# Four slots for the gathered rows of a first graph convolution, and one load of the sort moved one step down SyncE's queue

## The chip, the cores and the metric

The kernel runs on one core of a Trainium2 chip. The metric is the device time of one launch in microseconds (us), as the median of several runs.

## What is computed

The reference is a stack of four residual graph layers over 25000 edges and 50000 nodes with 128 features, each on `relu(layernorm(x))`. Only the first layer's first half, and the order of the edges, matter here:

```python
def _sage_conv(x, src, dst, Wl, Wr, b, n_nodes):
    msgs = x[src]
    agg = jax.ops.segment_sum(msgs, dst, num_segments=n_nodes)
    cnt = jax.ops.segment_sum(jnp.ones((src.shape[0],), x.dtype), dst, num_segments=n_nodes)
    agg = agg / jnp.maximum(cnt, 1.0)[:, None]
    return agg @ Wl + x @ Wr + b

h = jnp.maximum(_layernorm(x, axis=-1), 0.0)
x = x + _L0_gnn_ref(h, edge_index, ...)   # _sage_conv, relu, _sage_conv
```

Three more layers follow, with edge weights, edge messages and an attention over the edges. They are the same before and after.

## The kernel before

Edges are padded to 49 groups of 512 (`NG = 49`, `ROWS = 512`, `J = 4` tiles of 128), nodes to 98 blocks of 512, so that two node blocks go with each group. The kernel is a sequence of phases with a barrier between them. Each phase has five engine programs written by hand. Each program is a `ring_loop`: a list of stages `(lag, function)`. Step `u` of the loop calls each stage in the order of the list, for group `u - lag`. The slot `s` is the group's number modulo the count of slots, and `k` counts the earlier uses of that slot. The order of instructions on an engine, and of transfers in SyncE's queue, is therefore just this order of stages. Between the engines stand semaphores alone.

**The sort** (`sort_edges`) gives each edge its row in an order by destination, and scatters the edge rows (768 bytes each) there. Per group SyncE loads the keys, spread over all partitions (`sort_key_row`, L551), and the edge rows (`sort_edge_in`, L555), and copies 512 KB of `x` into `x_table` (L560). VectorE searches the keys for repeats (L499, L503, semaphore `dup_done`) and picks each edge's place (L443, L625). ScalarE turns the place into an integer (L642). GpSimd scatters the rows in four indirect transfers (L579, semaphore `placed`). All buffers have two slots. On VectorE the order within a step is encode(g), pick(g-1), repeats(g). SyncE's step is one stage, `load`, followed by the copy:

```python
if not first:
    sp.wait_ge(r_q["dup_done"], g - 1)
sp.dma_start(key_row[:, s, :], ...).then_inc(row_landed[s], 16)
if not first:
    sp.wait_ge(placed[s], 16 * J * k)
sp.dma_start(edge_in[:, s, :, :], ...).then_inc(edges_landed[s], 16)
```

After the last group SyncE waits for the copies and then stores four columns per node into `x_table` (L566). The phase ends when that has landed.

**The first convolution** (`first_convolution`, tiles named `c1_...`, which the profile shows as `c_...`) runs per group as follows. ScalarE writes the row numbers (`index`, L946, L948). GpSimd gathers source rows into `c_xs` and destination rows into `c_xd`, in four transfers each (L233). SyncE loads the mask and two node blocks (L831, L835). VectorE measures all of these rows (L752), and after ScalarE's square root computes scale and shift (`factors`, L912 to L918) and normalises the destination rows (L767). ScalarE normalises the source and node rows (L761). TensorE turns them (L225). VectorE scans the source rows over the edges (L903), ScalarE takes the other turned rows from their banks (L969, L974), and TensorE multiplies: eight products for the edges (L1017, L1019), then eight for the nodes (L1033). Each fp32 product is two records in the profile. VectorE adds the bias (`evict`, L884, L890), and SyncE stores the results (L845, L848) and the gathered destination rows (`x_dst`, L840, semaphore `x_stored`).

The order within a step is, on VectorE, measure(g), evict(g-2), factors(g), normalise(g), scan(g-1). On ScalarE it is save(g), root(g), normalise(g), copy_turned(g-1), index(g+2). On TensorE it is multiply(g-2), then turn(g-1). SyncE issues load(g+1), which waits for scan(g-1), then store_x(g), then store_y(g-3). GpSimd gathers group g once group g-2 is normalised and its `x_dst` store has landed.

Of the kernel before, what the change touches and what calls it, by code (L numbers as in the profile page):

```python
# [8 lines left out]
U32 = mybir.dt.uint32  # L9
ALU = mybir.AluOpType  # L10
# [3 lines left out]
P = 128  # L14
D = 128
J = 4
# [58 lines left out]
def gnn_kernel(nc, ins, out, n_nodes, n_edges):  # L75
# [11 lines left out]
    with ExitStack() as ctx:  # L87
# [9 lines left out]
        def sem2(name):  # L97
            return [sem(f"{name}_{n}") for n in range(2)]
# [118 lines left out]
        def means(stats):  # L217
            return stats.rearrange("p n (t c) -> p (n t) c", c=3)[:, :, 1]
# [294 lines left out]
        def sort_edges():  # L513
# [15 lines left out]
            with ExitStack() as phase:  # L529
# [15 lines left out]
                with nc.Block() as block:  # L545
                    @block.sync
                    def _(sp):
                        def load(g, k, s, first):
                            if not first:
                                sp.wait_ge(r_q["dup_done"], g - 1)  # L550
                            sp.dma_start(key_row[:, s, :], ins["dst_rows"][bass.ds(g, 1), :].rearrange("a e -> (a e)")  # L551
                                         .partition_broadcast(P)).then_inc(row_landed[s], 16)
                            if not first:
                                sp.wait_ge(placed[s], 16 * J * k)
                            sp.dma_start(edge_in[:, s, :, :], ins["edge_rows"][bass.ds(g * ROWS, ROWS), :]  # L555
                                         .rearrange("(a p) c -> p a c", p=P)).then_inc(edges_landed[s], 16)

                        def copy_x(g, k, s, first):
                            n = NODES // NG
                            sp.dma_start(x_table[bass.ds(g * n, n), 0:D], ins["x"][bass.ds(g * n, n), :]  # L560
                                         ).then_inc(copied, 16)
                        ring_loop(sp, NG, 2, [(0, load), (0, copy_x)])
                        sp.wait_ge(copied, 16 * NG)
                        sp.wait_ge(nodes_vec, 7)
                        sp.wait_ge(nodes_zero, 1)
                        sp.dma_start(x_table[:, D:XT_W].rearrange("(l h) c -> h l c", h=HI), node_cols[:, :, :]  # L566
                                     ).then_inc(nodes_stored, 16)
                        sp.wait_ge(nodes_stored, 16)
# [203 lines left out]
        def first_convolution():  # L772


            idx_ready = sem("c1_idx_ready")
            got_src = sem2("c1_got_src")
            got_dst = sem2("c1_got_dst")
            mask_landed = sem2("c1_mask_landed")
            x_landed = sem4("c1_x_landed")
            stats_done = sem("c1_stats_done")  # L780
# [14 lines left out]
            node_mm = sem2("c1_node_mm")  # L795
            y_done = sem("c1_y_done")
            node_done = sem2("c1_node_done")
            x_stored = sem2("c1_x_stored")
            y_stored = sem2("c1_y_stored")
            node_stored = sem4("c1_node_stored")  # L800
            vec = sem("c1_vec")
# [1 line left out]
            with ExitStack() as phase:  # L803
                def tile(name, shape, dt=F32):
                    return phase.enter_context(nc.sbuf_tensor("c1_" + name, shape, dt))
                idx_a = tile("idx_a", [P, 2, J], U32)
                idx_b = tile("idx_b", [P, 2, J], U32)
                xs = tile("xs", [P, 2, J, XT_W])
                xd = tile("xd", [P, 2, J, XT_W])
                mask = tile("mask", [P, 2, ROWS], BF16)  # L810
                xn = tile("xn", [P, 4, J, D])
                stats = tile("stats", [P, 2, 8, 6])
# [12 lines left out]
                with nc.Block() as block:  # L825
                    @block.sync
                    def _(sp):
# [15 lines left out]
                        def store_y(g, k, s, first):  # L843
                            sp.wait_ge(y_done, g + 1)
                            sp.dma_start(block_rows(y1_table, g), y[:, s, :]).then_inc(y_stored[s], 16)  # L845
                            for n in range(2):
                                sp.wait_ge(node_done[n], g + 1)
                                sp.dma_start(block_rows(y1_table, 2 * g + n, EDGES), yn[:, 2 * s + n, :]  # L848
                                             ).then_inc(node_stored[2 * s + n], 16)
                        ring_loop(sp, NG, 2, [(1, load), (2, store_x), (5, store_y)])  # L850
                        all_landed(sp, x_stored, NG)
                        all_landed(sp, y_stored, NG)
                        all_landed(sp, node_stored, NB)
# [1 line left out]
                    @block.gpsimd  # L855
                    def _(pool):
                        def fetch(g, k, s, first):
                            wait_on_pool(pool, idx_ready, g + 1)
                            if not first:
                                wait_on_pool(pool, src_normed, g - 1)  # L860
                                wait_on_pool(pool, dst_normed, g - 1)
                                wait_on_pool(pool, saved, g - 1)
                                wait_on_pool(pool, x_stored[s], 16 * k)
                            gather(pool, xs, idx_a, s, x_table, got_src[s])
                            gather(pool, xd, idx_b, s, x_table, got_dst[s])
                        ring_loop(pool, NG, 2, [(1, fetch)])

                    @block.vector
                    def _(dve):
                        def measure(g, k, s, first):  # L870
                            dve.wait_ge(got_src[s], 16 * J * (k + 1))
                            measure_rows(dve, stats[:, s], xs[:, s], 0)
                            dve.wait_ge(got_dst[s], 16 * J * (k + 1))
                            measure_rows(dve, stats[:, s], xd[:, s], 2)
                            for n in range(2):
                                dve.wait_ge(x_landed[2 * s + n], 16 * (k + 1))
                                last = measure_rows(dve, stats[:, s], xn[:, 2 * s + n], 4 + 2 * n)
                            last.then_inc(stats_done, 1)

                        def evict(g, k, s, first):  # L880
# [23 lines left out]
                                                   ALU.add).then_inc(scanned, 1)  # L904

                        def factors(g, k, s, first):
                            dve.wait_ge(std_ready, g + 1)
                            if not first:
# [3 lines left out]
                            dve.reciprocal(scale[:, s, :], std[:, s, :]).then_inc(scale_done, 1)  # L912
                            dve.wait_ge(scale_done, 2 * g + 1)

                            dve.tensor_tensor(scale[:, s, 0:J], scale[:, s, 0:J], xd[:, s, :, D + 1], ALU.mult
                                              ).then_inc(scale_done, 1)
                            dve.wait_ge(scale_done, 2 * g + 2)
                            dve.scalar_tensor_tensor(shift[:, s, :], means(stats[:, s]), -1.0, scale[:, s, :], ALU.mult,  # L918
                                                     ALU.mult).then_inc(shift_ready, 1)

                        def normalise(g, k, s, first):
                            dve.wait_ge(shift_ready, g + 1)
                            if not first:
                                dve.wait_ge(dst_turned, g - 1)
                            norm_apply_dve(dve, hd[:, s], xd[:, s], scale[:, s, J:2 * J], shift[:, s, J:2 * J]
                                           ).then_inc(dst_normed, 1)
# [14 lines left out]
                    def _(act):  # L941
# [33 lines left out]
                                               ).then_inc(node_copied[n], 1)  # L975

                        def normalise(g, k, s, first):
                            act.wait_ge(shift_ready, g + 1)
                            if not first:
                                act.wait_ge(src_turned, g - 1)  # L980
                            norm_apply(act, hs[:, s], xs[:, s], scale[:, s, 0:J], shift[:, s, 0:J]
                                       ).then_inc(src_normed, 1)
                            if not first:
                                for n in range(2):
                                    act.wait_ge(node_turned[n], g - 1)
                            for n in range(2):
                                c = slice((2 + n) * J, (3 + n) * J)
                                last = norm_apply(act, hn[:, 2 * s + n], xn[:, 2 * s + n], scale[:, s, c],
                                                  shift[:, s, c])
                            last.then_inc(node_normed, 1)  # L990
                        ring_loop(act, NG, 2, [(2, save), (2, root), (2, normalise), (3, copy_turned), (0, index)])

                    @block.tensor
                    def _(pe):
# [15 lines left out]
                        def multiply(g, k, s, first):  # L1010
# [1590 lines left out]
```

## Time and profile before

| | us |
|---|---|
| median of 3 runs | 4337.65 |
| lowest, highest | 4325.62, 4339.34 |
| the profiled execution | 4324.42 |
| its span | 4322.7 |

Busy share of the span: VectorE 66%, TensorE 64%, GpSimd 58%, ScalarE 41%. The profile gives busy time per engine, a chain of waits, groups of instructions by source line, DMA issues, and a timeline. POOL is GpSimd, DVE is VectorE, ACT is ScalarE, PE is TensorE (PEld its weight loads), SPq is SyncE's queue of DMA issues. "Idle before" is time in which the engine waited, with what ended it.

### The profile page before, as it was taken

How to read it: one execution, taken by the hardware profiler on the slowest of the kernel's cores; microseconds unless marked ns; L12 is line 12 of the kernel's file. 1: busy time of each engine (PE TensorE's matmuls, PEld its weight loads, DVE VectorE, ACT ScalarE, POOL GpSimd, SP SyncE). 2: the span in 40 equal slices, each digit the busy share in tenths (PEclk: the TensorE clock that was granted, in tenths of full speed). 3: DMA queues.
4: the chain of work that ended last, by engine and by line, in shares of the span. 5: the costliest groups of instructions: out<-in, count | busy, mean ns of one | idle time of the engine just before them, and what ended most of it. 6: DMA issues, size and time to landing. Idle time of an engine off the chain costs nothing. (4 is left out here: it accounts for less than half of the span.)

```text
span 4322.7 us, 61944 instructions
## 1 busy us (share of the span) xinstructions
PE 2749.3 (64%) x13162; PEld 2155.4 (50%) x13162; DVE 2859.9 (66%) x7109; ACT 1788.9 (41%) x4372; POOL 2522.4 (58%) x2374
## 2 busy tenths in 40 slices
PE   4666315555556777767777747878757777772365
PEld 1333115555556777745555535555545555552344
DVE  7767415555556999957787758888845555555654
ACT  0444224554544666557777743333333333331000
POOL 0555325555546888757777746777745545552477
PEclk9888657777777888878888868888879888886555
DMA  1677995555556999947767755666623333333464
GB/s 36 178 195 197 130 56 152 163 152 162 154 171 227 347 342 347 342 161 257 248 238 253 249 174 177 202 192 201 190 91 98 95 95 96 95 94 46 123 171 139
DMA packets 710264, 760.30 MB, mean 176 GB/s; under 512 B 235944, under 2 KB 456030, under 8 KB 710188
## 3 DMA queue, kind: packets, MB, share of 16 engines
q1 hardware_dynamic: 615884, 608.96, 48.3%
q0 software_dynamic: 69056, 150.30, 11.5%
q10 hardware_dynamic: 25248, 0.20, 0.6%
q8 instruction: 26, 0.43, 0.0%
q14 instruction: 50, 0.41, 0.0%
HBM read 428.11 MB, written 356.75 MB: 182 GB/s over the span
## 5 line engine op out<-in xcount | busy, mean ns | idle before, releaser
L233 POOL DMA_INDIRECT l_hs<-h_table,l_idx x392 | 403.7, 1030 | 279.3 <-PE bank L225 107.7
L233 POOL DMA_INDIRECT c_xs<-x_table,c_idx_a x196 | 185.1, 945 | 353.8 <-DMA x_dst<-c_xd 187.6
L233 POOL DMA_INDIRECT sc_xs<-x_table,sc_idx x196 | 201.6, 1029 | 300.2 <-issue 280.3
L1017 PE MATMUL bank<-w_L_gnn_W1l,c_sums 128*128 128x128 f32 x392 | 135.3, 447 | 304.6 <-ACT c_hd_t L969 212.1
L579 POOL DMA_INDIRECT sorted_edges<-sort_edge_in,sort_place_u x196 | 204.9, 1045 | 197.8 <-ACT sort_place_u L642 150.2
L2486 POOL DMA_INDIRECT out<-l_o,l_row x196 | 206.7, 1054 | 167.5 <-DVE l_o L2529 109.3
L471 PE MATMUL bank<-sc_table,sc_hi_turned 128*128 128x392 f32 x392 | 183.9, 599 | 143.8 <-DVE sc_picked_cols L443 143.8
L1017 PEld LDWEIGHTS bank<-w_L_gnn_W1l,c_sums 128*128 128x128 f32 x392 | 109.7, 328 | 315.5 <-issue 315.1
L1822 POOL DMA_INDIRECT out<-l_ot,l_out_idx x196 | 220.7, 1126 | 68.5 <-issue 58.2
L233 POOL DMA_INDIRECT c_ys<-y_table,c_idx x196 | 201.9, 1030 | 89.2 <-issue 48.2
L752 DVE BATCH_NORM_STATS2 c_stats<-c_xd 128x6 f32<-128x256 f32 x98 | 37.4, 424 | 298.6 <-DMA c_xd<-x_table,c_idx_b 298.6
L2089 POOL DMA_INDIRECT by_source<-sc_line,sc_place_u x196 | 190.8, 973 | 73.7 <-issue 58.8
L1700 DVE TENSOR_TENSOR_SCAN sc_hd_t<-sc_mask,sc_end_cols,bank 128x512 f32<-128x512 bf16 x49 | 62.7, 1280 | 242.9 <-PE bank L225 242.9
L233 POOL DMA_INDIRECT c_xd<-x_table,c_idx_b x196 | 185.4, 946 | 59.7 <-issue 59.7
L1300 PE MATMUL bank<-w_L_gnn_W2l,c_sums 128*128 128x128 f32 x392 | 133.8, 436 | 127.6 <-DVE c_sums L1177 127.6
L1978 PE MATMUL bank<-w,l_hd_t 128*128 128x128 f32 x392 | 136.1, 443 | 106.9 <-DVE l_sums L1848 106.9
L1033 PE MATMUL bank<-w,l_hn_t 128*128 128x128 f32 x784 | 117.2, 297 | 126.7 <-DVE l_x L1527 126.7
L471 PEld LDWEIGHTS bank<-sc_table,sc_hi_turned 128*128 128x128 f32 x392 | 77.7, 220 | 209.7 <-DVE sc_picked_cols L443 186.7
L471 PE MATMUL bank<-sort_table,sort_hi_turned 128*128 128x392 f32 x392 | 178.2, 609 | 2.4
L1918 ACT ACTIVATE l_hs_t<-bank 128x512 f32<-128x512 f32 x49 | 29.3, 597 | 359.8 <-PE bank L225 359.8
L1300 PEld LDWEIGHTS bank<-w_L_gnn_W2l,c_sums 128*128 128x128 f32 x392 | 108.5, 325 | 138.9 <-DVE c_sums L1177 77.3
L761 ACT ACTIVATE l_hn<-l_xn,l_shift,l_scale 128x128 f32<-128x128 f32 x392 | 156.1, 480 | 51.5 <-DVE l_shift L1511 51.5
(342 smaller groups left out, 9634.9 us busy)
## 6 DMA issues: line engine op xcount, KB each, us to landing
c_xn<-x SPq DMA_DIRECT2D x196, 256.0 KB, 5.1
x_table<-l_x SPq DMA_DIRECT2D x147, 256.0 KB, 4.2
x_table<-x SPq DMA_DIRECT2D x49, 512.0 KB, 6.3
y_table<-c_yn SPq DMA_DIRECT2D x98, 256.0 KB, 4.8
c_yn<-y_table SPq DMA_DIRECT2D x98, 256.0 KB, 5.7
h_table<-c_hn SPq DMA_DIRECT2D x98, 256.0 KB, 6.8
x_bare<-c_xhn SPq DMA_DIRECT2D x98, 256.0 KB, 6.8
l_xn<-x_bare SPq DMA_DIRECT2D x98, 256.0 KB, 2.8
```

The costliest lines, as they stand in the source:

```text
L233: pool.indirect_dma_start(into[:, s, j, :], None, table_ap, bass.IndirectOffsetOnAxis(ap=idx[:, s, j:j + 1], axis=0)).then_inc(done, 16)
L471: pe.matmul(row_banks[a % n][:, 0:LO], t["hi_turned"][:, s, a * P:(a + 1) * P], t["table"][:, s, :], start=True, stop=True).then_inc(q["ro ...
L579: pool.indirect_dma_start(sorted_edges, bass.IndirectOffsetOnAxis(ap=place_u[:, s, a:a + 1], axis=0), edge_in[:, s, a, :], None).then_inc( ...
L761: last = act.activation(into[:, j, :], x[:, j, 0:D], ACT.Relu, bias=shift[:, j:j + 1], scale=scale[:, j:j + 1])
L1017: pe.matmul(o, in_order(sums[:, s, :], j), weights["L0_gnn_W1l"][:, :], start=True, stop=False)
L1033: last = pe.matmul(bank[:, j * D:(j + 1) * D], left[:, j * P:(j + 1) * P], right, start=True, stop=True)
L1300: pe.matmul(o, in_order(sums[:, s, :], j), weights["L0_gnn_W2l"][:, :], start=True, stop=False)
L1700: return dve.tensor_tensor_scan(into[:, ::-1], mask[:, 1:ROWS + 1][:, ::-1], bank[:, ::-1], e["cols"][:, bass.ds(g, 1)], ALU.mult, ALU.max)
L1822: pool.indirect_dma_start(out, bass.IndirectOffsetOnAxis(ap=out_idx[:, s, j:j + 1], axis=0), ot[:, s, j, :], None).then_inc(written[s], 16)
L1978: pe.matmul(o, in_order(hd_t[:, s, :], j), w_2[:, 0, :], start=True, stop=False)
L2089: pool.indirect_dma_start(by_source, bass.IndirectOffsetOnAxis(ap=place_u[:, s, j:j + 1], axis=0), line[:, s, j, :], None).then_inc(placed ...
L2486: pool.indirect_dma_start(out, bass.IndirectOffsetOnAxis(ap=row[:, s, j:j + 1], axis=0), o[:, s % 2, j, :], None).then_inc(written[s % 2], 16)
```

## The change

In the sort, SyncE's one loading stage becomes two. The key load stays at lag 0, and the load of the edge rows moves to lag 1. In the first convolution the gathered rows, their row numbers and the semaphores of the gathers and of the `x_dst` store get four slots instead of two. All other tiles keep two, through `half` or `s % 2`. GpSimd's waits reach back to group g-4 instead of g-2. Lags on all engines except for GpSimd and the `index` stage grow by one, so that a group's rows can be fetched up to three groups ahead. In SyncE's list the store of `x_dst` now stands ahead of the load. The order of the other stages against each other is the same. The core of the diff:

```diff
@@ sort_edges, SyncE
-                        def load(g, k, s, first):
+                        def load_keys(g, k, s, first):
                             if not first:
                                 sp.wait_ge(r_q["dup_done"], g - 1)
                             sp.dma_start(key_row[:, s, :], ...
+
+                        def load_edges(g, k, s, first):
                             if not first:
                                 sp.wait_ge(placed[s], 16 * J * k)
...
-                        ring_loop(sp, NG, 2, [(0, load), (0, copy_x)])
+                        ring_loop(sp, NG, 2, [(0, load_keys), (1, load_edges), (0, copy_x)])
@@ first_convolution
-            got_src = sem2("c1_got_src")
-            got_dst = sem2("c1_got_dst")
+            got_src = sem4("c1_got_src")
+            got_dst = sem4("c1_got_dst")
...
-            x_stored = sem2("c1_x_stored")
+            x_stored = sem4("c1_x_stored")
...
-                idx_a = tile("idx_a", [P, 2, J], U32)
-                idx_b = tile("idx_b", [P, 2, J], U32)
-                xs = tile("xs", [P, 2, J, XT_W])
-                xd = tile("xd", [P, 2, J, XT_W])
+                idx_a = tile("idx_a", [P, 4, J], U32)
+                idx_b = tile("idx_b", [P, 4, J], U32)
+                xs = tile("xs", [P, 4, J, XT_W])
+                xd = tile("xd", [P, 4, J, XT_W])
...
-                        ring_loop(sp, NG, 2, [(1, load), (2, store_x), (5, store_y)])
+                        ring_loop(sp, NG, 4, [(3, store_x), (2, half(load)), (6, half(store_y))])
...
-                                wait_on_pool(pool, src_normed, g - 1)
-                                wait_on_pool(pool, dst_normed, g - 1)
-                                wait_on_pool(pool, saved, g - 1)
+                                wait_on_pool(pool, src_normed, g - 3)
+                                wait_on_pool(pool, dst_normed, g - 3)
+                                wait_on_pool(pool, saved, g - 3)
...
-                        ring_loop(pool, NG, 2, [(1, fetch)])
+                        ring_loop(pool, NG, 4, [(1, fetch)])
...
-                        ring_loop(dve, NG, 2, [(2, measure), (4, evict), (2, factors), (2, normalise), (3, scan)])
+                        ring_loop(dve, NG, 4, [(3, measure), (5, half(evict)), (3, factors), (3, normalise), (4, half(scan))])
...
-                        ring_loop(act, NG, 2, [(2, save), (2, root), (2, normalise), (3, copy_turned), (0, index)])
+                        ring_loop(act, NG, 4, [(3, save), (3, half(root)), (3, normalise), (4, half(copy_turned)), (0, index)])
...
-                        ring_loop(pe, NG, 2, [(4, multiply), (3, turn)])
+                        ring_loop(pe, NG, 4, [(5, half(multiply)), (4, half(turn))])
```

## Rows read from the trace of the kernel before

**Rows 1.** Busy time by engine, clock and DMA, sort and first convolution

```profile
core 0: us, PE busy (x) PEld busy (x) DVE busy (x) ACT busy (x) POOL busy (x), PEclk, DMA share, GB/s
...
110.00:500.00 390.00, 244.71 (x784) 127.23 (x784) 274.99 (x1078) 164.65 (x338) 203.11 (x195) 0.82 0.73 191
...
602.00:1320.00 718.00, 388.61 (x2352) 377.14 (x2352) 366.25 (x935) 348.31 (x1032) 371.47 (x393) 0.73 0.52 154
```

**Rows 2.** Waits, 600 to 1100 us: total, times, longest

```profile
DVE c_stats L752 <- DMA c_xd<-x_table,c_idx_b: 208.8, 35, 7.4
...
POOL c_xs L233 <- DMA x_dst<-c_xd: 134.9, 31, 6.1
```

**Rows 3.** Timeline of one period of the first convolution: start, duration, idle before

```profile
805.98 0.94 POOL L233 DMA_INDIRECT c_xs<-x_table,c_idx_a  x1 [1.55 <-DMA x_dst<-c_xd]
...
811.47 0.24 DVE L912 RECIPROCAL c_scale<-c_std 128x16 f32<-128x16 f32 x1
...
813.20 1.26 DVE L903 TENSOR_TENSOR_SCAN c_sums<-c_mask,c_sums,bank 128x512 f32<-128x512 bf16 x1
...
815.27 0.90 SPq L835 DMA_DIRECT2D c_xn<-x  x2
816.43 0.57 SPq L840 DMA_DIRECT2D x_dst<-c_xd  x1
816.86 0.57 ACT L969 ACTIVATE c_hd_t<-bank 128x512 f32<-128x512 f32 x1
...
817.53 0.81 PE L1017 MATMUL bank<-w_L_gnn_W1l,c_sums 128*128 128x128 f32 x2 [8.01 <-ACT c_hd_t L969]
...
821.18 3.15 PE L1033 MATMUL bank<-w_L_gnn_W1r,c_hn_t 128*128 128x128 f32 x16
...
821.75 0.94 POOL L233 DMA_INDIRECT c_xs<-x_table,c_idx_a  x1 [6.10 <-DMA x_dst<-c_xd]
...
824.98 0.24 DVE L912 RECIPROCAL c_scale<-c_std 128x16 f32<-128x16 f32 x1
```

**Rows 4.** Groups of instructions, 700 to 1300 us: busy, mean ns, idle before

```profile
L233 POOL DMA_INDIRECT c_xd<-x_table,c_idx_b x167 | 158.0, 946 | 50.9 <-issue 50.9
...
L1033 PE MATMUL bank<-w_L_gnn_W1r,c_hn_t 128*128 128x128 f32 x672 | 107.4, 327 | 0.0
```

**Rows 5.** Timeline: second and last of the 49 reciprocals of the first convolution

```profile
626.85 0.25 DVE L912 RECIPROCAL c_scale<-c_std 128x16 f32<-128x16 f32 x1 [0.38 <-ACT c_std L757]
...
1295.24 0.24 DVE L912 RECIPROCAL c_scale<-c_std 128x16 f32<-128x16 f32 x1
```

**Rows 6.** Waits in the sort, 200 to 500 us

```profile
DVE sort_key_cols L499 <- DMA sort_key_row<-dst_rows: 65.3, 37, 2.9
```

**Rows 7.** Timeline of one period of the sort

```profile
299.84 0.96 POOL L579 DMA_INDIRECT sorted_edges<-sort_edge_in,sort_place_u  x1 [4.15 <-ACT sort_place_u L642]
...
301.24 0.17 DVE L499 COPY sort_key_cols<-key_f 128x4 f32 x1 [2.62 <-DMA sort_key_row<-dst_rows]
...
306.92 0.16 DVE L625 SCALAR_TENSOR_TENSOR sort_place<-sort_picked_cols,dup 128x4 f32<-128x4 f32 x1
...
308.23 0.95 POOL L579 DMA_INDIRECT sorted_edges<-sort_edge_in,sort_place_u  x1 [2.92 <-ACT sort_place_u L642]
...
308.95 0.39 SPq L555 DMA_DIRECT2D sort_edge_in<-edge_rows  x1
...
310.71 0.35 SPq L551 DMA_DIRECT2D sort_key_row<-dst_rows  x1
```

**Rows 8.** DMA issues, 100 to 500 us: count, KB each, median us to landing

```profile
sort_edge_in<-edge_rows SPq DMA_DIRECT2D x48, 384.0 KB, 3.6
...
x_table<-sort_node_cols SPq DMA_DIRECT2D x1, 784.0 KB, 66.6
```

**Rows 9.** Timeline: scatters of the fourth and the last of 49 groups, node store

```profile
139.21 0.96 POOL L579 DMA_INDIRECT sorted_edges<-sort_edge_in,sort_place_u  x1 [5.17 <-ACT sort_place_u L642]
...
497.29 0.96 POOL L579 DMA_INDIRECT sorted_edges<-sort_edge_in,sort_place_u  x1 [2.05 <-ACT sort_place_u L642]
498.44 0.40 SPq L566 DMA_DIRECT2D x_table<-sort_node_cols  x1
```

More of the change, by code:

```diff
@@ L870, in measure @@
                         def measure(g, k, s, first):
+                            c = s % 2
                             dve.wait_ge(got_src[s], 16 * J * (k + 1))
-                            measure_rows(dve, stats[:, s], xs[:, s], 0)
+                            measure_rows(dve, stats[:, c], xs[:, s], 0)
                             dve.wait_ge(got_dst[s], 16 * J * (k + 1))
-                            measure_rows(dve, stats[:, s], xd[:, s], 2)
+                            measure_rows(dve, stats[:, c], xd[:, s], 2)
                             for n in range(2):
-                                dve.wait_ge(x_landed[2 * s + n], 16 * (k + 1))
-                                last = measure_rows(dve, stats[:, s], xn[:, 2 * s + n], 4 + 2 * n)
+                                dve.wait_ge(x_landed[2 * c + n], 16 * (2 * k + s // 2 + 1))
+                                last = measure_rows(dve, stats[:, c], xn[:, 2 * c + n], 4 + 2 * n)
                             last.then_inc(stats_done, 1)
@@ L906, in factors @@
                         def factors(g, k, s, first):
+                            c = s % 2
                             dve.wait_ge(std_ready, g + 1)
-                            if not first:
+                            if not (first and s < 2):
                                 dve.wait_ge(src_normed, g - 1)
@@ L911, in factors @@
                                 dve.wait_ge(node_normed, g - 1)
-                            dve.reciprocal(scale[:, s, :], std[:, s, :]).then_inc(scale_done, 1)
+                            dve.reciprocal(scale[:, c, :], std[:, c, :]).then_inc(scale_done, 1)
                             dve.wait_ge(scale_done, 2 * g + 1)
-                            dve.tensor_tensor(scale[:, s, 0:J], scale[:, s, 0:J], xd[:, s, :, D + 1], ALU.mult
+                            dve.tensor_tensor(scale[:, c, 0:J], scale[:, c, 0:J], xd[:, s, :, D + 1], ALU.mult
                                               ).then_inc(scale_done, 1)
                             dve.wait_ge(scale_done, 2 * g + 2)
-                            dve.scalar_tensor_tensor(shift[:, s, :], means(stats[:, s]), -1.0, scale[:, s, :], ALU.mult,
+                            dve.scalar_tensor_tensor(shift[:, c, :], means(stats[:, c]), -1.0, scale[:, c, :], ALU.mult,
                                                      ALU.mult).then_inc(shift_ready, 1)
                         def normalise(g, k, s, first):
+                            c = s % 2
                             dve.wait_ge(shift_ready, g + 1)
-                            if not first:
+                            if not (first and s < 2):
                                 dve.wait_ge(dst_turned, g - 1)
-                            norm_apply_dve(dve, hd[:, s], xd[:, s], scale[:, s, J:2 * J], shift[:, s, J:2 * J]
+                            norm_apply_dve(dve, hd[:, c], xd[:, s], scale[:, c, J:2 * J], shift[:, c, J:2 * J]
                                            ).then_inc(dst_normed, 1)
-                        ring_loop(dve, NG, 2, [(2, measure), (4, evict), (2, factors), (2, normalise), (3, scan)])
+                        ring_loop(dve, NG, 4, [(3, measure), (5, half(evict)), (3, factors), (3, normalise), (4, half(scan))])
                         dve.wait_ge(saved, NG)
@@ L977, in normalise @@
                         def normalise(g, k, s, first):
+                            h = s % 2
                             act.wait_ge(shift_ready, g + 1)
-                            if not first:
+                            if not (first and s < 2):
                                 act.wait_ge(src_turned, g - 1)
-                            norm_apply(act, hs[:, s], xs[:, s], scale[:, s, 0:J], shift[:, s, 0:J]
+                            norm_apply(act, hs[:, h], xs[:, s], scale[:, h, 0:J], shift[:, h, 0:J]
                                        ).then_inc(src_normed, 1)
-                            if not first:
+                            if not (first and s < 2):
                                 for n in range(2):
@@ L987, in normalise @@
                                 c = slice((2 + n) * J, (3 + n) * J)
-                                last = norm_apply(act, hn[:, 2 * s + n], xn[:, 2 * s + n], scale[:, s, c],
-                                                  shift[:, s, c])
+                                last = norm_apply(act, hn[:, 2 * h + n], xn[:, 2 * h + n], scale[:, h, c],
+                                                  shift[:, h, c])
                             last.then_inc(node_normed, 1)
-                        ring_loop(act, NG, 2, [(2, save), (2, root), (2, normalise), (3, copy_turned), (0, index)])
+                        ring_loop(act, NG, 4, [(3, save), (3, half(root)), (3, normalise), (4, half(copy_turned)), (0, index)])
                     @block.tensor
```

## Prediction

> **What bounds the kernel now.** I read the page for the stages, then busy time by stage, then for the two stages that change the waits and the timeline of one period. In both stages no engine is full: VectorE, the busiest in the sort, works 275 of 390 us, and GpSimd in the first convolution 371 of 718 us [rows 1]. So each stage goes at the pace of a loop of waits, and the reader is to look for the loop, not for the busy engine.
>
> First convolution. From the second reciprocal to the last are 47 periods in 1295.24 - 626.85 = 668.4 us, so 14.22 us each [rows 5]. VectorE waits for gathered rows, and GpSimd waits to gather until the store of `x_dst` has landed [rows 2]. One turn of that loop: gather g starts; its rows are measured; SyncE issues store_x(g) only behind load(g+1), that is behind scan(g-1); the store lands; the same slot is gathered again. In the row the scan starts at 813.20, the node loads go at 815.27, the store at 816.43, and GpSimd goes on at 821.75 after 6.10 us of idling [rows 3]. With two slots one turn is two periods. That is the loop which the change cuts.
>
> Sort. From the fourth group's scatter to the last are 45 periods in 497.29 - 139.21 = 358.1 us, so 7.96 us each [rows 9]. VectorE waits for the keys, 65.3 us over 37 groups, 1.76 us each [rows 6]. The keys of g+1 are issued behind the edge rows of g, and these wait for the scatter of g-2 to land. In the row the edge load is issued at 308.95 and the next keys at 310.71, behind it and the copy [rows 7].
>
> **The change in the first convolution.** Four slots release the gather of g from g-2. What limits GpSimd then is its own work: eight transfers at 0.946 us with 50.9/167 = 0.305 us of issue between them [rows 4], 10.0 us; I add 0.6 us for five waits at the head of a group (an estimate, twice the gap of one issue). So 10.6 us. But a second loop, which the change does not touch, closes in every single period. It is hidden now, because the gathers are a little later. I follow it in a period in which it decides [rows 3]:
> - factors(g) at 811.47 to ScalarE's copy of the turned rows at 816.86: 5.39 us. ScalarE must first normalise group g (twelve tiles).
> - to TensorE's first product at 817.53: 0.67.
> - edge products up to 821.18: 3.65.
> - node products: 3.15 here. On average 107.4 us over 42 groups of 16 records = 2.56 [rows 4].
> - from their end, 824.33, to factors(g+1) at 824.98: 0.65. VectorE adds the last bias, and evict(g-1) stands ahead of factors(g+1) in its order.
>
> The sum is 5.39 + 0.67 + 3.65 + 2.56 + 0.65 = 12.92 us. The row's own period is 13.51. The lags change, but the order of stages on VectorE, ScalarE and TensorE is the same, so the loop stays, and it is above GpSimd's 10.6. From the second reciprocal on (the first two groups had free slots already) 47 x (14.22 - 12.92) = 61 us are gained. The stall goes from "VectorE waits for gathered rows" to "VectorE waits for TensorE's node products".
>
> Its size hangs on TensorE's clock, on average 0.73 of full in this stage [rows 1]: the products come after an idle time of 8.01 us in the row [rows 3], and the granted clock moves between its two levels, 1.2 and 2.4 GHz. The 3.15 us of node products are the slow end; half of it, 1.58, the fast one. So this loop is 11.9 to 13.5 us with the edge products as they are. I take the mean of 42 groups, since the idle time ahead of the edge products stays at some 5 us (5.39 + 0.67 after factors, less the turning that is left). The Trainium skill, "TensorE: Matmul & The Clock Gate", section "HAM oscillation — how this bites in real kernels", says that a TensorE which stalls every round starts each round at the lower clock; the idle time in the row and the 0.73 agree. By it the 3.65 us of edge products remain.
>
> The other edits here cost nothing, with this cover. Store_x ahead of load: its wait (gather landed) is over long before scan(g-1), since a gather now starts after index(g), at the end of the step of g-3, and has nearly three periods; without that cover the load of node rows would stand behind a gather. Three such periods are 38.8 us, and the gather needs 10.6 us plus landing. Load(g+1) waits for scan(g-1) as before. The node rows go out 3.80 us after factors and must be measured before the edge products are done, 9.71 us after factors [rows 3]: 5.9 us of cover. The stores of y and the node results move up by at most the 1.16 us between the node loads and the `x_dst` store. ScalarE's index writes are the same. Unrolled code is longer, and the loop branches half as many.
>
> **The change in the sort.** SyncE's step becomes keys(i), edges(i-1), copy(i). Keys(i) stand behind edges(i-2) instead of edges(i-1), so they go one period, about 8 us, earlier, against 1.76 us of wait [rows 6]. Their other wait, `dup_done` of i-2, is a full period earlier as well. So the wait of VectorE goes. Edges(i-1) keep their own condition, the scatter of i-3, and go out at the same moment as before. All three transfers move against each other in one queue: edge rows now queue behind keys instead of ahead of them, but those keys are issued most of a period earlier.
>
> What binds next has two candidates. VectorE's own round: 301.24 to 307.08 is 5.84 us for repeats, encode and pick [rows 7]; subtracting 1.76 from 7.96 gives 6.2. The edge slots: from a scatter's start at 299.84 to the load into its slot at 308.95 is 9.11 us, landing takes 3.6 [rows 8], and GpSimd needs some 1.1 us after a releaser (306.92 + 0.16 to 308.23, of which ScalarE is part) [rows 7]. That is 13.8 us for two periods, 6.9 each. It is the later one. The DMA engines are busy at 0.73 [rows 1]; at 6.9 us per group it is 0.73 x 7.96/6.9 = 0.84, so landings get longer. No row shows by how much. From below it is nothing (6.9). If the two landings of the loop, 3.6 us and as an estimate as much again for the scatter, grow with the share (0.84/0.73 = 1.15), two periods get 7.2 x 0.15 = 1.1 us longer, 7.45 each. The far end is no gain, 7.96 (rival B). I take 7.15, between the two near ones. The gain is 45 x (7.96 - 7.15) = 36 us. The Trainium skill, "DMA: Bandwidth & Descriptors", section "Issuing engines are not separate DMA queues", speaks against the change: transfers of SyncE and GpSimd run on the same 16 engines and interleave, so an earlier key load takes room from a scatter. No run here shows it yet; by it alone landings grow and the 7.45 would hold.
>
> At the end of the stage the last edge load (released by the scatter of two groups back) and the copies are done some 4.8 us before the last scatter starts (two periods of 14.3 less 9.11 and 0.4), while now the node store goes 1.15 us after it [rows 9]. That store lands after 66.6 us [rows 8] and ends the stage, so up to 5.9 us more; with two groups of scatters beside it I count 4.
>
> **Sum.** 61 + 36 + 4 = 101 us. Against the profiled execution, 4324.4 (span 4322.7 and 1.7 around it), this is 4223. The median of the runs shown lies 13 us above the profiled one, the lowest 1 us above. I add 5: **4228 us**. No other phase is touched.
>
> **Rivals.**
> - A, TensorE's clock rises: with less idling it stays at its upper level through the edge products too. Then 3.65 becomes 1.83 and 2.56 becomes 1.58, the loop is 10.1 us, and GpSimd's 10.6 binds. The gain there is 47 x 3.6 = 170 us and the total 4119. Against it: the idle time of 5 us is left. Chance 6%.
> - B, the sort gains nothing: edges and scatters land later by what the keys come earlier, and 7.96 stays. For it: DMA at 0.73 and one queue for three transfers. Only the convolution gains: 4268. Chance 10%.
> - C, the compute loop is really at 13.5, the slow end, in all groups: 47 x 0.72 = 34 us instead of 61, total 4255. For it: the very period from which it is read has 13.51. Chance 12%.
> - D, the change does not do what it says in the convolution, since load(g) now queues behind store_x(g-1): node rows arrive late and take the place of the gathers as the wait. It decides from 5.9 us of delay on; then the convolution stays at 14.2 and the total is 4289. Chance 4%.
> - E, slower: the edge loads land late behind keys in the ring. It decides where edge and scatter landings grow by more than 2 x (7.96 - 6.9) = 2.1 us per two periods. Each us beyond costs 0.5 x 45 = 22 us, and it would take some 3 us more to eat the convolution's 61. At 5 us beyond, it would be 4228 + 40 + 110 = 4378. Against it: a landing now takes 3.6 in all. Chance 2%.
>
> **How the numbers follow.** My forecast holds 66%. Its own range, with 11.9 to 13.5 in the one stage and 6.9 to 7.45 in the other, from 4169 to 4269, is drawn in because both ends rarely meet: 4195 to 4262. The range over the cases takes in B and C and stops short of A, E and most of D: 4185 to 4280. A measurement of this kernel can tell 0.3%, 13 us. All cases but E, and mixtures that nearly cancel, are faster by more: faster 0.95, within 0.3% 0.03, slower 0.02.
>
> **What would show it.** In the convolution: reciprocals 12.9 us apart; no wait of GpSimd for `x_dst`; its idle time ended by the index writes instead; VectorE's wait for `c_xd` gone and that for the node products (L1033) in its place; GpSimd busy 58% of each period. In the sort: no wait for keys; 7.15 us between groups; GpSimd waiting for `sort_edge_in` in many groups; DMA share above 0.8; the node store issued before the last scatter. The prediction is wrong if reciprocals are over 13.5 us apart or under 11.9, or if the groups of the sort are still 7.9 apart.

## The result, and the profile after

| | before | after |
|---|---|---|
| median, us | 4338.49 (4325.62 to 4343.63) | 4240.35 (4234.88 to 4242.83) |
| span of the profiled execution | 4322.7 | 4239.7 |

Four runs of each on one chip. The ratio is 0.9776, 95% interval 0.9753 to 0.98: 98 us, 2.2% faster. A second comparison on another chip (below) gives 0.9792, 0.9769 to 0.9815. The forecast was 4228.

The first thing to read is busy time by stage: engine, clock, DMA share, GB/s. Lines of the source are now two to six higher (L912 is L916, L1033 is L1039).

```profile
core 0: us, PE busy (x) PEld busy (x) DVE busy (x) ACT busy (x) POOL busy (x), PEclk, DMA share, GB/s
110.00:470.00 360.00, 229.51 (x784) 118.58 (x784) 274.85 (x1077) 164.46 (x338) 191.69 (x195) 0.87 0.80 208
...
568.00:1226.00 658.00, 392.82 (x2352) 381.67 (x2352) 375.91 (x935) 342.63 (x1026) 370.34 (x392) 0.75 0.58 167
```

VectorE's busy time in the sort is the same 275 us as in [rows 1], in 30 us less. No engine is full in either stage, as before. So both stages still go at the pace of a loop of waits.

**First convolution.** The second and the last reciprocal, as in [rows 5]:

```profile
592.00 0.25 DVE L916 RECIPROCAL c_scale<-c_std 128x16 f32<-128x16 f32 x1 [0.38 <-ACT c_std L759]
...
1202.95 0.24 DVE L916 RECIPROCAL c_scale<-c_std 128x16 f32<-128x16 f32 x1
```

That is 610.95 us for 47 periods, 13.00 each against 14.22, so 57 us less. One period in the timeline, to be laid beside [rows 3]:

```profile
800.28 0.24 DVE L916 RECIPROCAL c_scale<-c_std 128x16 f32<-128x16 f32 x1
...
804.08 0.89 SPq L837 DMA_DIRECT2D c_xn<-x  x2
...
805.67 0.57 ACT L974 ACTIVATE c_hd_t<-bank 128x512 f32<-128x512 f32 x1
...
806.34 0.81 PE L1023 MATMUL bank<-w_L_gnn_W1l,c_sums 128*128 128x128 f32 x2 [4.96 <-issue]
...
808.47 1.57 DVE L754 BATCH_NORM_STATS2 c_stats<-c_xn 128x6 f32<-128x256 f32 x4 [3.89 <-DMA c_xn<-x]
...
809.99 3.15 PE L1039 MATMUL bank<-w_L_gnn_W1r,c_hn_t 128*128 128x128 f32 x16
...
810.33 0.69 DVE L887 TENSOR_TENSOR c_y<-bank,b_L_gnn_b 128x512 f32<-128x512 f32 x1 [0.28 <-PE bank L1025]
...
811.94 0.69 DVE L893 TENSOR_TENSOR c_yn<-bank,b_L_gnn_b 128x512 f32<-128x512 f32 x1 [0.92 <-PE bank L1039]
...
813.18 0.69 DVE L893 TENSOR_TENSOR c_yn<-bank,b_L_gnn_b 128x512 f32<-128x512 f32 x1 [0.55 <-PE bank L1039]
813.79 0.24 DVE L916 RECIPROCAL c_scale<-c_std 128x16 f32<-128x16 f32 x1
```

The terms of the forecast are all here: 5.39 us to ScalarE's copy, 0.67 to the first product, 3.65 to the node products, 3.15 for these, 0.65 to the next reciprocal, 13.51 in all. Means over all 47 periods, taken from the same rows of each, are 5.34, 0.70, 3.60, 2.67 and 0.68 us, 13.00 in all. But the waits of this stage, 620 to 1200 us (total, times, longest), do not put that loop first among VectorE's:

```profile
...
DVE c_stats L754 <- DMA c_xn<-x: 185.5, 45, 4.5
ACT c_hs L763 <- DVE c_shift L922: 150.0, 44, 4.3
...
DVE c_yn L893 <- PE bank L1039: 39.2, 72, 1.0
```

Where [rows 2] had VectorE waiting for gathered rows and GpSimd for the `x_dst` store, VectorE now waits 4 us a period for the node rows. In the timeline that wait ends at 808.47, measuring takes 1.57, and then VectorE waits three times more for TensorE, 0.28 + 0.92 + 0.55 us. So the long wait is over before VectorE needs the products, and it is the short waits behind it that hold up the next reciprocal. Experiments 5 and 6 test this reading.

**Sort.** The scatters of the fourth and the last group and the node store, as in [rows 9]:

```profile
140.88 0.96 POOL L581 DMA_INDIRECT sorted_edges<-sort_edge_in,sort_place_u  x1 [5.70 <-DMA sort_edge_in<-edge_rows]
...
463.93 0.39 SPq L568 DMA_DIRECT2D x_table<-sort_node_cols  x1
...
467.22 0.96 POOL L581 DMA_INDIRECT sorted_edges<-sort_edge_in,sort_place_u  x1 [0.30 <-issue]
```

326.3 us for 45 groups are 7.25 us each, against 7.96. The node store goes out 3.3 us ahead of the last scatter instead of 1.15 behind it. The next phase begins at 531.1 instead of 566.1 us, 35 us earlier. The loop over the edge slots in the timeline, where the release now names the edge rows instead of the place:

```profile
352.36 0.95 POOL L581 DMA_INDIRECT sorted_edges<-sort_edge_in,sort_place_u  x1 [2.82 <-DMA sort_edge_in<-edge_rows]
...
354.62 0.39 SPq L557 DMA_DIRECT2D sort_edge_in<-edge_rows  x1
...
356.06 0.49 SPq L551 DMA_DIRECT2D sort_key_row<-dst_rows  x1
...
361.71 0.38 SPq L557 DMA_DIRECT2D sort_edge_in<-edge_rows  x1
...
366.33 0.96 POOL L581 DMA_INDIRECT sorted_edges<-sort_edge_in,sort_place_u  x1 [2.09 <-DMA sort_edge_in<-edge_rows]
```

From a group's scatter to the load into its slot (361.71) are 9.35 us, from there to that slot's scatter 4.62, two periods in 13.97. This pair is a short one: over the groups the two parts average 9.8 and 4.8 us, 7.3 a period.

VectorE's wait for the keys, 200 to 450 us, has shrunk and is still there. It is 1.0 us a group instead of the 1.76 of [rows 6]:

```profile
DVE sort_key_cols L499 <- DMA sort_key_row<-dst_rows: 35.1, 28, 2.6
```

### The profile page after: what moved, and what is told of

The parts are those of the page before. It is cut to its first block and busy times, and to the rows that moved or that the text cites. A ratio compares the mean times of both kernels' runs of the same rounds, so it can differ in the third digit from the quotient of the medians.

```text
span 4239.7 us, 61604 instructions
## 1 busy us (share of the span) xinstructions
PE 2739.8 (65%) x13162; PEld 2149.6 (51%) x13162; DVE 2875.3 (68%) x7109; ACT 1783.3 (42%) x4372; POOL 2507.9 (59%) x2374
## 5 line engine op out<-in xcount | busy, mean ns | idle before, releaser
L581 POOL DMA_INDIRECT sorted_edges<-sort_edge_in,sort_place_u x196 | 193.4, 987 | 179.6 <-DMA sort_edge_in<-edge_rows 109.5
L754 DVE BATCH_NORM_STATS2 c_stats<-c_xn 128x6 f32<-128x256 f32 x196 | 71.9, 421 | 190.4 <-DMA c_xn<-x 189.0
L1039 PE MATMUL bank<-w,l_hn_t 128*128 128x128 f32 x784 | 117.1, 296 | 129.5 <-DVE l_x L1533 129.5
L1039 PEld LDWEIGHTS bank<-w,l_hn_t 128*128 128x128 f32 x784 | 103.1, 205 | 140.9 <-issue 139.8
```

The lines of the kernel that those rows point to most:

```text
L581: pool.indirect_dma_start(sorted_edges, bass.IndirectOffsetOnAxis(ap=place_u[:, s, a:a + 1], axis=0), edge_in[:, s, a, :], None).then_inc( ...
L1039: last = pe.matmul(bank[:, j * D:(j + 1) * D], left[:, j * P:(j + 1) * P], right, start=True, stop=True)
```

## Experiments

Twelve kernels in three batches. The kernels of one batch ran on one chip, beside the kernel before, so changes are compared within a batch. "Period" is the time between reciprocals, (last - second)/47, the first of the 48 intervals (10 to 11 us) being left out as above.

**1 and 2. One part of the change at a time.** The diffs are the two halves of the change.

> The kernel before with the sort's part of the change alone. Theory: the keys no longer wait behind the edge rows' slot, and the slots of the edge rows set the pace at 7.2 to 7.3 us per group instead of 7.96; the store of the node columns starts before the last scatter. The stage ends some 35 us earlier, so 4303 us against 4338. Rival: the two parts of the change are not independent (the phases that nothing touches ran 9 us longer in the profile after), and this part alone costs some of that later: then the gain is 25 us or less and the extra shows behind the first convolution.

> The kernel before with the first convolution's part of the change alone. Theory: reciprocals 13.0 us apart instead of 14.2, 57 us less, 4281 us. Rival: part of the gain came from the sort's earlier end or is given back in the next phases: then under 48 us.

Before: 4356.35 us on this chip. The sort alone: 4320.45 (ratio 0.9935, 0.991 to 0.996), 36 us. The convolution alone: 4299.31 (0.9873, 0.9848 to 0.9899), 57 us. Its reciprocals span 641.7 to 1262.6, again 13.0 us each. The parts add up to 93 us, and the stages of the two profiles show 35 + 57 = 92. Each interval is some 11 us wide to either side, and within it the parts are independent.

**3 and 4. Slots or order?** The convolution's part is two edits at once. Number 3, on the kernel before:

```diff
-ring_loop(sp, NG, 2, [(1, load), (2, store_x), (5, store_y)])
+ring_loop(sp, NG, 2, [(2, store_x), (1, load), (5, store_y)])
```

> The kernel before (two slots, old sort) with one edit: in the first convolution's SyncE list the store of x_dst stands ahead of the load. Theory: the loop of two periods loses its wait behind the scan. What is left of it is index write to GpSimd 8.2 us after factors, 10 us of gathering, 4 us of landing, 3.8 us from the last landed row to the next factors, 26.0 us for two periods, 13.0 each, just about as long as the compute loop; so 13.0 to 13.5 us between reciprocals and 4338 - 35 to 57, that is 4281 to 4303 us. Four slots are then hardly needed. Rival: the slots are what counts, the order alone leaves 14.2 us and 4338.

Number 4, on the changed kernel:

```diff
-ring_loop(sp, NG, 4, [(3, store_x), (2, half(load)), (6, half(store_y))])
+ring_loop(sp, NG, 4, [(2, half(load)), (3, store_x), (6, half(store_y))])
```

> The changed kernel with one edit undone: SyncE's list in the first convolution has the load ahead of the store of x_dst again, with four slots. Theory: with four slots the late store has two more periods of room, so 13.0 us between reciprocals stay and the time is that of the changed kernel, 4240 us. Rival: the order gives part of the gain (stores of y go out earlier, the load is not behind): 10 us or more slower.

Number 3 took 4317.2 us (0.9923, 0.9899 to 0.9946), 39 us less, period 13.4. Swapping two entries of one list buys two thirds of the convolution's 57 us. Number 4 took 4264.55 (0.9797, 0.977 to 0.9824), 92 us less, period 13.0, as the changed kernel. With four slots the order is worth nothing that could be told. The slots take the gather loop below the compute loop; the order alone does so nearly, with 0.4 us a period left.

**5, 6 and 7. What is the 13.0?** Number 5 loads the node rows ahead of the scan:

```diff
+def load_nodes(g, k, s, first):
+    if not first:
+        wait_on_sync(sp, node_normed, g - 1)
+    ... the two loads of xn, taken out of load ...
-ring_loop(sp, NG, 4, [(3, store_x), (2, half(load)), (6, half(store_y))])
+ring_loop(sp, NG, 4, [(2, half(load_nodes)), (3, store_x), (2, half(load)), (6, half(store_y))])
```

> The changed kernel with the load of node rows split from the mask's load, so that it no longer waits for the scan and goes out some 10 us earlier. The profile after names these loads as VectorE's longest wait (189 us over 46 groups). Theory: that wait only fills time in which the loop through ScalarE's normalising and TensorE's node products is the bound; the wait goes to the products, reciprocals stay 13.0 us apart, 4240 us. Rival: the wait that the profile names is the bound; then up to 4 us per group, limited by GpSimd's 10.6, go: 113 us, 4127 us.

Number 6 moves one stage on VectorE:

```diff
-ring_loop(dve, NG, 4, [(3, measure), (5, half(evict)), (3, factors), (3, normalise), (4, half(scan))])
+ring_loop(dve, NG, 4, [(3, measure), (3, factors), (3, normalise), (5, half(evict)), (4, half(scan))])
```

> The changed kernel with VectorE's evict(g-2) moved behind factors(g) and normalise(g) in its step. Theory: this cuts the loop of 13.0 us, since factors no longer stand behind TensorE's node products, but the node rows' loads then close a loop of their own: scan to load 0.24, landing 5.2, measuring 1.4, factors 0.75, normalising 1.8, evict 2.0, scan 1.3, in all 12.7 us. So 12.7 us between reciprocals, 14 us less, 4226 us. Rival (the node loads were the bound all along and evict costs nothing): no change, 4240.

Number 7 has both.

> Both edits of the two kernels above at once. Theory: both loops are cut, GpSimd's own work, 10.6 us per group, is next: 47 x 2.4 = 113 us less than the changed kernel, 4127 us. Rival: the two edits together give no more than the better one of them, since something else (ScalarE, TensorE's clock) is at 12.7 as well: 4226.

The kernel before took 4331.47 us on this chip. The changed kernel was not run there; taking off the 98 us of the result gives 4233 for it.

| | us | ratio to before | period |
|---|---|---|---|
| 5, node rows early | 4239.55 | 0.9786 (0.9769 to 0.9802) | 13.0 |
| 6, evict moved | 4198.76 | 0.9687 (0.9669 to 0.9704) | 12.1 |
| 7, both | 4098.71 | 0.9461 (0.9442 to 0.948) | 10.0 |

Taking away VectorE's longest wait left the period at 13.0, and the time 7 us above the 4233 instead of below. In number 5, 700 to 1050 us, the wait has become one for TensorE's edge products (L1027):

```profile
ACT c_hs L763 <- DVE c_shift L924: 164.5, 27, 6.9
DVE c_y L889 <- PE bank L1027: 116.0, 27, 4.6
```

Moving the evict, which is in none of the long waits, gave 35 us against the 4233 and 41 against number 5. So the 13.0 is the loop through factors, ScalarE, TensorE and evict. The forecast for number 6 was 12.7 and the measured period 12.1, so the second loop (scan, node load, measure, factors, evict, scan) is 0.6 us shorter than the sum. One turn of it in number 6:

```profile
802.71 1.26 DVE L906 TENSOR_TENSOR_SCAN c_sums<-c_mask,c_sums,bank 128x512 f32<-128x512 bf16 x1
...
804.84 1.00 SPq L837 DMA_DIRECT2D c_xn<-x  x2
...
809.24 1.64 DVE L754 BATCH_NORM_STATS2 c_stats<-c_xn 128x6 f32<-128x256 f32 x4 [3.96 <-DMA c_xn<-x]
...
811.26 0.25 DVE L916 RECIPROCAL c_scale<-c_std 128x16 f32<-128x16 f32 x1 [0.38 <-ACT c_std L759]
...
812.99 0.68 DVE L887 TENSOR_TENSOR c_y<-bank,b_L_gnn_b 128x512 f32<-128x512 f32 x1
...
814.79 1.27 DVE L906 TENSOR_TENSOR_SCAN c_sums<-c_mask,c_sums,bank 128x512 f32<-128x512 bf16 x1
```

That is 12.08 us. Landing took 4.40 where 5.2 was counted, and factors with normalising 1.73 where 2.55 was. From the scan to the node load it was 2.13 for 1.54, and from measuring to factors 2.02 for 1.4. The loop is real: in number 6 the wait for the node rows stays, and only with both cut does the stage fall to 10.0. There GpSimd is full. Its gathers in number 7, 700 to 1000 us, with busy time, mean ns and idle before:

```profile
L233 POOL DMA_INDIRECT c_xd<-x_table,c_idx_b x120 | 113.6, 947 | 36.6 <-issue 36.6
```

120 of one kind are 30 groups in 300 us, and eight times 0.947 + 0.305 is 10.0. The 0.6 us that the forecast added for five waits is not in this row: they cost nothing beyond the ordinary gap.

**8 and 12. What is the 7.25 of the sort?** Number 8 gives the edge rows and the places four slots:

```diff
-edge_in = ... [P, 2, J, ES_W]      place_u = ... [P, 2, J]
+edge_in = ... [P, 4, J, ES_W]      place_u = ... [P, 4, J]
-ring_loop(sp, NG, 2, [(0, load_keys), (1, load_edges), (0, copy_x)])
+ring_loop(sp, NG, 4, [(0, half(load_keys)), (1, load_edges), (0, copy_x)])
... the semaphores edges_landed and placed, and the rings of GpSimd and ScalarE, go to four slots too ...
```

> The changed kernel with four slots in the sort for the edge rows and the places, instead of two. Theory: the slots of the edge rows set the 7.25 us; with four VectorE's own round of 6.2 to 6.4 us is next: 45 x 0.9 = 40 us less, 4200 us. Rival: the DMA engines, busy at 0.80, set it; landings get longer by what the slots give, and the time stays within 10 us of 4240.

Number 12 takes the copies out of the loop:

```diff
-ring_loop(sp, NG, 2, [(0, load_keys), (1, load_edges), (0, copy_x)])
+ring_loop(sp, NG, 2, [(0, load_keys), (1, load_edges)])
+ring_loop(sp, NG, 2, [(0, copy_x)])
```

> The changed kernel with the 49 copies of x taken out of the sort's loop and issued behind it, where nothing hides them, so it is slower as a whole; only the pace of the sort's groups counts. Theory: the landing of scatters grew from 3.9 to 5.0 us since the DMA engines are busier; without the copies (a third of the bytes) landings shrink, and the groups go at 6.3 to 6.6 us instead of 7.25. Rival: the landing is as long by itself, the pace stays at 7.0 or more.

Number 8 took 4189.17 us (0.9661, 0.9638 to 0.9683), 50 us less than number 5 beside it and 44 less than the 4233. Numbers 8 and 12 run the sort at 6.28 us a group (195 steps between scatters in 306 us in each). Number 12 as a whole took 4337.77 us, one run. Here are 150 to 400 us of the changed kernel, of number 8 and of number 12:

```profile
150.00:400.00 250.00, 158.60 (x546) 81.68 (x545) 192.06 (x752) 116.89 (x241) 133.89 (x137) 0.88 0.82 214
```

```profile
150.00:400.00 250.00, 174.31 (x630) 88.21 (x631) 219.43 (x864) 132.67 (x274) 156.59 (x158) 0.91 1.00 247
```

```profile
150.00:400.00 250.00, 172.79 (x633) 87.42 (x632) 219.40 (x866) 133.83 (x275) 174.79 (x158) 0.92 0.53 166
```

VectorE is busy 219.4 of 250 us in both, at a DMA share of 1.00 and of 0.53. Both ways out of the slots' loop end at the same pace, and what they share is VectorE's round, which the forecast had at 6.2. The landings tell what the copies did. From the end of a group's last scatter instruction to the load into its slot the mean is 3.9 us before, 4.9 after and 1.6 in number 12. In number 8 the DMA issues show edge rows landing after 6.6 us instead of 3.6:

```profile
sort_edge_in<-edge_rows SPq DMA_DIRECT2D x40, 384.0 KB, 6.6
```

and with four slots this costs nothing: the pace is that of number 12. So the 7.25 was the two slots, stretched by landings that are slower beside the copies. (Number 12 also takes the copy's issue, some 0.6 us, out of SyncE's queue ahead of the keys; no run parts the two.) The Trainium skill, "DMA: Bandwidth & Descriptors", section "Issuing engines are not separate DMA queues", has transfers of SyncE and GpSimd interleave on the same engines; the 1.6 against 4.9 us agrees.

**9. The changed kernel again.**

> The changed kernel itself, so that the next three have it on their chip, and to see how far untouched phases move by themselves: behind the first gather of the second convolution the profile before had 3003.9 us, the one after 3013.5. Theory (chance of the execution): this one lies anywhere between 3003 and 3015. Rival (the change costs them 9 us): 3013 again.

4253.01 us against 4344.05 (0.9792, 0.9769 to 0.9815), 91 us. The first gather of the second convolution, in the profile before, the profile after and this one:

```profile
L233 POOL DMA_INDIRECT c_ys<-y_table,c_idx x196: 940/947/1424, 1318.8 to 1806.9; - x196
```

```profile
L233 POOL DMA_INDIRECT c_ys<-y_table,c_idx x196: 940/949/1422, 1226.2 to 1712.2; - x196
```

From there to the end of the span are 3003.9, 3013.5 and, with 1235.7 of 4250.6, 3014.9 us. Number 3, which only swaps two entries of a list of the kernel before and so keeps its length, has 3003.2. All the others, numbers 1 and 2 among them, lie between 3010.0 and 3020.7. The theory of chance had this one anywhere between 3003 and 3015, so 3014.9 fits both theories. But the two short stretches stand in executions that were quick for their kernels: the profiled one of the kernel before took 4324.42 us, 14 below the median, and that of number 3 took 4309.4, 8 below. The longest stretch, 3020.7 in number 10, is in one 9 us above its median. The medians show no such cost for the whole change either: 98 and 91 us, where the two stages give 92. So at least a part of these 7 to 17 us is chance of the execution. Whether the change costs the untouched phases anything stays open. The one sign of it is on the chip of numbers 1 to 4: there the second reciprocal comes 43 us earlier in number 1 than in number 2, while its median gained 36, by the interval 17 to 39.

**10 and 11. All together, and the same without slots.**

> The changed kernel with evict moved back, node rows loaded early and four slots for the sort's edge rows. Theory: the stages are apart from each other, so the gains add: 142 us from the first two and 50 us from the third, 4240 - 192 = 4048 us. Rival: they share something (a faster sort hands over a colder or busier machine); then 10 us or more are missing.

> The kernel before with two slots and the old sort, but all of the convolution's other edits: store of x_dst ahead of the load, evict moved back, node rows loaded early. It differs from the pair of those edits on four slots (10.0 us between reciprocals) by the slots and the sort. Theory: with the compute loop cut, the gather loop of two slots is alone: 26 us per two periods less the 2 us of evict that stood between measuring and factors, so 12 to 13 us between reciprocals, 4338 - 60 to 100. Rival: the order is what counts and slots are not needed at all: 10.0 us and 4338 - 200.

Number 10 is the changed kernel with the edits of 5, 6 and 8. It took 4056.39 us (0.9332, 0.931 to 0.9353), 197 us less than the changed kernel beside it, where 192 were expected. The gains add, to within 5 us. It is faster than both kernels of this study. Number 11 has the edits of 3, 5 and 6 on two slots and the old sort: 4252.45 us (0.9789, 0.9767 to 0.9811), period 12.2. VectorE's longest wait, 700 to 1050 us, is the old one again:

```profile
DVE c_stats L752 <- DMA c_xd<-x_table,c_idx_b: 91.5, 17, 7.3
```

So beside the order the slots are worth 0.4 us a period while the compute loop holds the stage at 13.0, and 12.2 - 10.0 = 2.2 us once it is cut.

## Why the prediction was right, and where it was off

- *The gather loop sets 14.22.* Right: either way of cutting it (2, 3, 4) takes the stage to 13.0 or 13.4.
- *The compute loop of 12.92 is next, not GpSimd.* Right, at 13.00, and the means of the five terms bear it out one by one. The only term that is off by more than 0.05 us is the node products. Their mean was taken from the kernel before, where the gathers set the pace. In the group's row, 620 to 1200 us, 118.3 us over 708/16 = 44.25 groups are 2.67 instead of the 2.56 of [rows 4]. The stage gains 57 us, not 61.

```profile
L1039 PE MATMUL bank<-w_L_gnn_W1r,c_hn_t 128*128 128x128 f32 x708 | 118.3, 337 | 0.0
```

- *The stall goes to "VectorE waits for TensorE's node products".* The loop is right, but the wait to look for was named wrongly. VectorE's biggest one is for the node rows, whose cover was given as 5.9 us. The failed step is this cover: it left out that the rows must land and be measured in it. Issued at 804.08, in use at 808.47, measured by 810.04, they take 4.39 + 1.57 = 5.96 us, so nothing of the 5.9 was left. It cost nothing, since VectorE still waits 1.75 us behind it. Rival D's 5.9 us of delay was therefore too generous as well.
- *TensorE's clock stays low for the edge products.* Right. Granted clock in the changed kernel for edge and node products of the period from 800.28, and then for the node products of the period from 1073.21:

```profile
806.40:809.90 3.50, 3.50 (x16) 3.50 (x17) 1.38 (x4) 1.29 (x7) 0.94 (x1) 0.50 0.90 341
810.00:813.10 3.10, 3.10 (x19) 3.10 (x19) 1.43 (x3) 0.32 (x1) 2.49 (x3) 0.59 0.67 199
...
1082.60:1084.50 1.90, 1.90 (x20) 1.90 (x19) 1.76 (x4) 0.32 (x1) 1.45 (x2) 1.00 0.94 310
```

0.50 is the lower of the two levels, 1.2 GHz, after 4.96 us of idling. The Trainium skill, "TensorE: Matmul & The Clock Gate", section "HAM oscillation — how this bites in real kernels", says that an engine stalled in each round starts each round low; the 0.50 agrees. The fast end of the node products was set too low, at half of 3.15 = 1.58 us. At a granted clock of 1.00 they take 1.95, and the 3.15 goes with 0.59, not with 0.50. That the shortest periods, 12.0 us, come near the lower end of 11.9 is luck: the node products are longer there than counted, and the edge products shorter, 3.38 for 3.65.
- *The keys' wait goes, and the edge slots are next, 6.9 to 7.45, taken as 7.15.* The loop was right, and its size 7.25. The term that was too small is the growth of the landings, taken as half of 1.1 us in two periods. The edge rows' landing stayed at 3.6 us, but the scatter's alone grew from 3.9 to 4.9, by 1.26, where the DMA share grew by 1.10. The step that failed is "the wait of VectorE goes": 1.0 of its 1.76 us a group is left. The keys, now ahead of one edge load, still go out behind the one before it, which waits for a scatter to land (354.62 and then 356.06 in the timeline). This costs nothing while the slots set the pace. In all 30 us to the last scatter (45 x 0.71 less 1.7 us of a later start) and 4.4 for the node store, 35 instead of 40.
- *The sum, 101 us.* The stages give 92 at the start of the second convolution, and the two comparisons of medians 98 and 91. *No other phase is touched* holds for the code. The two profiled executions differ by 83 us only, since the later phases take 9.6 more in the one after; how much of that is chance of the execution is open (experiment 9).
- *4228.* It was worked out from the profiled 4324 plus 5, while the median before was 13 to 14 above the profiled execution. Taken from the median, the same sum gives 4237. The 5 us had no reason given; the gain itself was off by 3 us and this step by 9.

Rival C (13.5 in all groups) is excluded by the 13.00, though single periods do take 13.5. Rivals B and E are excluded by the 7.25 us a group, D by the 13.00 and experiment 5, A by the clock of 0.50.

## What to carry over

When a loop of waits is cut, look for the next loop that closes in the same period, and add up its links in one period in which it already decides: here the sum was right to 0.1 us, with a mean taken for the one term that varies much. A wait at the head of the list is not the bound if the engine waits again before the loop closes, and one run with the load issued earlier can test that. The order of stages on one engine can be worth more than slots.

## What was not expected of the hardware

The period is not steady. It runs through 12.0, 12.7, 13.2, 13.4 and 13.5 us and starts again. Six reciprocals of the changed kernel:

```profile
1073.21 0.24 DVE L916 RECIPROCAL c_scale<-c_std 128x16 f32<-128x16 f32 x1
...
1085.18 0.24 DVE L916 RECIPROCAL c_scale<-c_std 128x16 f32<-128x16 f32 x1
...
1097.89 0.24 DVE L916 RECIPROCAL c_scale<-c_std 128x16 f32<-128x16 f32 x1
...
1111.14 0.24 DVE L916 RECIPROCAL c_scale<-c_std 128x16 f32<-128x16 f32 x1
...
1124.54 0.24 DVE L916 RECIPROCAL c_scale<-c_std 128x16 f32<-128x16 f32 x1
...
1138.02 0.24 DVE L916 RECIPROCAL c_scale<-c_std 128x16 f32<-128x16 f32 x1
```

In the short ones the 16 records of node products take 1.95 us at a granted clock of 1.00, in the long ones 3.15 at 0.59. The work and its order are the same; TensorE's clock rises at another point of the period each time, in the period from 1073.21 before the edge products are done, in the one from 800.28 after that. And a DMA share of 1.00, with landings nearly twice as long (6.6 us for 3.6), took nothing from a stage whose buffers had slots enough.
